# An eight-core graph layer kernel: three GpSimd steps wait for the last scaled U, and the powers of two groups are taken first

**Trace summary.** How to read it: one execution, slowest core, us unless ns; L and a number is a source line. 1 busy time by engine, 2 the same in 40 slices (tenths; PEclk the granted TensorE clock), 3 DMA queues, 4 the chain that set the end, 5 groups by cost and what they waited for, 6 DMA issues and landing times.

```text
span 388.3 us, 7439 instructions; the slowest of 8 cores (383.3 to 388.3 us)
## 1 busy us (share of the span) xinstructions
PE 343.7 (88%) x2634; PEld 329.9 (85%) x2634; DVE 206.4 (53%) x387; ACT 106.9 (28%) x232; POOL 91.3 (24%) x98
## 2 busy tenths in 40 slices
PE   0066766999997999999999999999899999999996
PEld 0065666999987999999999999999799998988885
DVE  0346843694664458448454424122444687887734
ACT  0276554231530000000000000006003575787640
POOL 1021002102302200120303012000735566667220
PEclk9996577899997899999999999999999999999999
DMA  5999999999999899999999975533668061240001
GB/s 157 320 314 323 333 328 336 320 344 327 328 334 332 291 295 281 322 351 277 312 342 341 342 268 164 208 108 130 208 186 293 3 213 43 71 164 2 0 2 56
DMA packets 14869, 90.93 MB, mean 234 GB/s; under 512 B 1776, under 2 KB 2800, under 8 KB 4976
## 3 DMA queue, kind: packets, MB, share of 16 engines
q1 hardware_dynamic: 14832, 90.45, 70.7%
HBM read 89.92 MB, written 0.52 MB: 233 GB/s over the span
## 4 chain that ended last, share of the span: by engine, by line
PE 76%; DMA 14%; DVE 4%; ACT 3%; issue 2%; SPq 1%; DVEq 0%; ACTq 0%
PE ps L760 55%; DMA tiles<-adj 9%; PE ps L884 4%; PE ps L934 3%; PE ps L932 3%; PE ps L933 3%; DMA more_tiles<-adj 3%; DMA xs<-x 2%; PE ps L841 1%; PE ps L751 1%; ACT xs L671 1%; PE ps L801 1%; DVE rsum L502 1%; DVE xsum L490 1%; PE ps L871 1%
## 5 line engine op out<-in xcount | busy, mean ns | idle before, releaser
L760 PE MATMUL ps<-U,tiles 128*128 128x129 f32 (+1 forms) x1696 | 199.9, 279 | 5.0 <-DVE U L557 2.2
L760 PEld LDWEIGHTS ps<-U,tiles 128*128 128x128 f32 x1696 | 196.5, 195 | 6.1 <-issue 5.8
L704 ACT ACTIVATE hi<-tiles 128x1024 fp32r<-128x1024 f32 x16 | 16.6, 1051 | 157.1 <-PE ps L760 147.0
L573 DVE TENSOR_TENSOR acc<-acc,ps 128x258 f32<-128x258 f32 x56 | 23.2, 422 | 62.9 <-PE ps L760 62.7
L422 POOL TENSOR_TENSOR power<-degree,half_neg 128x4 f32<-128x4 f32 x8 | 8.1, 1009 | 153.5 <-DVE degree L523 153.5
L760 PE MATMUL ps<-U,more_tiles 128*128 128x129 f32 (+1 forms) x352 | 41.2, 275 | 0.1
L760 PEld LDWEIGHTS ps<-U,more_tiles 128*128 128x128 f32 x352 | 40.2, 191 | 0.5 <-issue 0.3
L751 PE MATMUL ps<-ident,hY 128*128 128x128 f32 x64 | 10.3, 314 | 27.7 <-ACT hY L666 23.9
L751 PEld LDWEIGHTS ps<-ident,hY 128*128 128x128 f32 x64 | 8.4, 162 | 28.7 <-issue 28.7
L801 PE MATMUL ps<-W1s,turned 128*128 128x128 f32 x128 | 25.3, 379 | 5.5 <-ACT turned L679 5.5
L801 PEld LDWEIGHTS ps<-W1s,turned 128*128 128x128 f32 x128 | 23.7, 286 | 7.2 <-issue 7.2
(11 more groups left out here) (77 smaller groups left out, 355.4 us busy)
## 6 DMA issues: line engine op xcount, KB each, us to landing
tiles<-adj SPq DMA_DIRECT2D x64, 1024.0 KB, 10.7
more_tiles<-adj SPq DMA_DIRECT2D x13, 1024.0 KB, 12.9
xs<-x SPq DMA_DIRECT2D x16, 512.0 KB, 7.8
out<-hY SPq DMA_DIRECT2D x4, 128.0 KB, 1.7
Wl1s<-Wl SPq DMA_DIRECT2D x1, 256.0 KB, 7.0
W1s<-W1t SPq DMA_DIRECT2D x1, 128.0 KB, 3.3
W2s<-W2t SPq DMA_DIRECT2D x1, 128.0 KB, 6.6
b2s<-b SPq DMA_DIRECT2D x1, 128.0 KB, 6.9
```

What stands on the lines that cost most here:

```text
L573: nc.vector.tensor_tensor(acc[:, at, 0:COL_ONE], acc[:, at, 0:COL_ONE], ps[:, 4 + half, 0:2 * UW].rearrange("p (b n) -> p b n", b=2)[:, :, ...
L704: nc.scalar.activation(hi[:, place], half_tile(stay[0], half)[0], ACT.Copy).then_inc(hi_ok, 1)
L760: last = nc.tensor.matmul(ps[:, bank, b * UW + cols.start:b * UW + cols.stop], tile[:, j, at:at + P], operand(j), start=opens and b == 0 a ...
```

**Old kernel.**

| | before |
|---|---|
| time, median of 3 | 388.87 us (388.55 to 389.20) |
| profiled execution, its own time | 389.87 us |
| its span, slowest core (core 0) | 388.3 us |
| spans of the 8 cores | 383.3 to 388.3 us |
| TensorE matmul busy | 343.7 us (88%) |
| VectorE busy | 206.4 us (53%) |
| ScalarE busy | 106.9 us (28%) |
| GpSimd busy | 91.3 us (24%) |
| TensorE's share of the chain that ended last | 76% |
| DMA's share of that chain | 14% |

**Task.**

```python
h = jnp.maximum(_layernorm(x, axis=-1), 0.0)
# layer 0: A = adj + I, d0 = rowsum(A) ** -0.5
h = (h @ W1.T + b1) @ W2.T + b2
x = x + (d0[:, None] * A * d0[None, :]) @ h
h = jnp.maximum(_layernorm(x, axis=-1), 0.0)
# layer 1: d1 = rowsum(adj) ** -0.5 (0 where the row sum is 0)
support = (d1[:, None] * adj * d1[None, :]) @ h
x = x + jax.nn.relu(support @ W + b)
```

**Patch.** Two waits are added on GpSimd. Its three remainders ahead of the last stage move behind the powers of group 7 and wait until all 8 scaled U are there; the two powers of groups 6 and 7 stand together. VectorE takes d1 of group 6 right after that group's last step, and the degrees, d0 and scaling of group 7 each one step earlier. ScalarE takes the squares of group 7 ("sq 7") ahead of the rounded tiles instead of behind three of them. The lists of TensorE and of the loads hold the same steps in the same order, only their line breaks differ, and are left out here.

```diff
 DVE_ORDER (cut)
-degA 6, add 1 5, d0 6, scaleU 6, radd 6, add 4 5, add 1 6, add 6 6, add 3 6, sum 7 7, add 0 6, add 5 6
-add 2 6, fold 7, eadd 7 2, d1 6, add 5 5, degA 7, add 4 4, d0 7, scaleU 7, add 2 5, badd, radd 7, lateadd 0
+degA 6, add 1 5, d0 6, scaleU 6, radd 6, d1 6, add 4 5, add 1 6, add 6 6, add 3 6, sum 7 7, add 0 6, add 5 6
+add 2 6, fold 7, eadd 7 2, degA 7, add 5 5, d0 7, scaleU 7, add 4 4, add 2 5, badd, radd 7, lateadd 0
 ACT_ORDER (cut)
-ucopy 7, sq 6, ohi 0 0, ohi 0 1, ohi 2 0, sq 7, ohi 2 1, b2a 0
+ucopy 7, sq 6, sq 7, ohi 0 0, ohi 0 1, ohi 2 0, ohi 2 1, b2a 0
 POOL_ORDER (cut)
-loop 4, pow0 5, norm 6, pow1 5, pow0 6, loop 5, loop 6
-olo 2 1, pow1 6, olo 2 0, norm 7, olo 0 1, pow0 7, ds 0, loop 7, pow1 7, b2 0, ds 2
+loop 4, pow0 5, norm 6, pow1 5, pow0 6, pow1 6, loop 5
+loop 6, norm 7, pow0 7, pow1 7, olo 2 1, olo 2 0, olo 0 1, ds 0, loop 7, b2 0, ds 2
@@ -421,6 +408,7 @@
                     pool.wait_ge(degA_ok, g + 1)
                     nc.gpsimd.tensor_tensor(power[:, 0], degree[:, 0], half_neg[:, :], ALU.pow).then_inc(power0_ok, 1)
                 if kind == "pow1":
+                    pool.wait_ge(degA_ok, g + 1)
                     nc.gpsimd.tensor_tensor(power[:, 1], degree[:, 1], half_neg[:, :], ALU.pow).then_inc(power1_ok, 1)
@@ -433,6 +421,7 @@
                 if kind == "olo":
                     half = step[2]
                     tile, low_half = half_tile(last_stay(OWN, g)[0], half)
+                    pool.wait_ge(U_ok, GROUPS)
                     pool.wait_ge(hi_ok, nth["ohi", g, half])
                     wait_multiplied(pool, g)
                     nc.gpsimd.tensor_tensor(low_half, tile, hi[:, high_of(g, half)[0]].bitcast(F32), ALU.subtract
```

More of the change, by code:

```diff
@@ L51 @@
 turn 0, hidden 0, turn 1, hidden 1, turn 2, hidden 2, turn 3, hidden 3, turn 4, hidden 4, deg 0, turn 5
[L52 to L60, removed]
+hidden 5, col 0 0, erow 1 0, turn 6, erow 3 0, erow 7 0, erow 4 0, erow 6 0, hidden 6, deg 1, erow 2 0, col 0 1
+col 1 1, turn 7, erow 5 0, erow 2 1, hidden 7, erow 3 1, deg 2, erow 6 1, erow 5 1, erow 3 2, col 0 2, col 1 2
+col 2 2, erow 5 2, erow 7 1, erow 4 1, deg 3, erow 6 2, erow 4 2, col 0 3, col 3 3, col 2 3, row 4 3, col 1 3
+deg 4, row 5 3, col 1 4, col 3 4, col 0 4, row 5 4, col 2 4, deg 5, row 6 3, row 6 4, col 0 5, col 3 5, row 6 5
+col 1 5, deg 6, row 7 3, col 4 5, col 1 6, col 6 6, row 7 4, bprep, col 3 6, row 7 5, row 7 6, col 0 6, col 5 6
+col 2 6, erow 7 2, deg 7, col 5 5, col 4 4, col 2 5, late 0, col 4 6, turn0 0, late 2, proj 0, turn0 2, late 3
+proj 2, turn0 3, late 4, proj 3, turn0 4, late 6, proj 4, turn0 6, late 1, own 0, proj 6, turn0 1, late 5
+proj 1, late 7, turn0 5, own 2, proj 5, own 3, turn0 7, own 4, proj 7, own 6, own 1, own 5, own 7
 """
@@ L67 @@
 eadd 3 2, add 0 2, sum 3 4, add 1 2, sum 3 7, add 2 2, sum 3 5, eadd 5 2, sum 3 6, eadd 7 1, fold 3, eadd 4 1
-degA 3, eadd 6 2, d0 3, scaleU 3, eadd 4 2, d1 3, sum 4 6, add 0 3, add 3 3, sum 4 7, add 2 3, sum 4 5
-sum 4 4, fold 4, degA 4, add 1 3, d0 4, scaleU 4, sum 5 7, radd 4, add 1 4, add 3 4, sum 5 6, d1 4, add 0 4
-sum 5 5, fold 5, add 2 4, sum 6 7, degA 5, d0 5, scaleU 5, add 0 5, radd 5, sum 6 6, d1 5, fold 6, add 3 5
-degA 6, add 1 5, d0 6, scaleU 6, radd 6, add 4 5, add 1 6, add 6 6, add 3 6, sum 7 7, add 0 6, add 5 6
@@ L72 @@
-add 2 6, fold 7, eadd 7 2, d1 6, add 5 5, degA 7, add 4 4, d0 7, scaleU 7, add 2 5, badd, radd 7, lateadd 0
[L73 to L76, removed]
+degA 3, eadd 6 2, d0 3, scaleU 3, eadd 4 2, d1 3, sum 4 6, add 0 3, add 3 3, sum 4 7, add 2 3, sum 4 5, sum 4 4
@@ new lines @@
+fold 4, degA 4, add 1 3, d0 4, scaleU 4, sum 5 7, radd 4, add 1 4, add 3 4, sum 5 6, d1 4, add 0 4, sum 5 5
+fold 5, add 2 4, sum 6 7, degA 5, d0 5, scaleU 5, add 0 5, radd 5, sum 6 6, d1 5, fold 6, add 3 5, degA 6
+add 1 5, d0 6, scaleU 6, radd 6, d1 6, add 4 5, add 1 6, add 6 6, add 3 6, sum 7 7, add 0 6, add 5 6, add 2 6
+fold 7, eadd 7 2, degA 7, add 5 5, d0 7, scaleU 7, add 4 4, add 2 5, badd, radd 7, lateadd 0, olov 0 0, add 4 6
+lateadd 2, x1 0, d1 7, stats2 0, lateadd 3, x1 2, lateadd 4, stats2 2, x1 3, lateadd 6, stats2 3, ylow 0, x1 4
@@ L77 @@
+lateadd 1, stats2 4, ylow 2, x1 6, ylow 3, olov 3 0, lateadd 5, stats2 6, x1 1, lateadd 7, stats2 1, ylow 4
+x1 5, olov 4 0, stats2 5, olov 4 1, ylow 6, olov 6 1, olov 6 0, ylow 1, x1 7, stats2 7, olov 5 0, olov 1 1
+ylow 5, olov 5 1, ylow 7, olov 7 1
 """
 ACT_ORDER = """
-relu0 0, turned0 0, sq 0, relu0 1, ucopy 0, turned0 1, sq 1, ucopy 1, relu0 2, turned0 2, sq 2, relu0 3
-ucopy 2, turned0 3, relu0 4, ucopy 3, turned0 4, sq 3, ucopy 4, relu0 5, turned0 5, ucopy 5, relu0 6, sq 4
-ecopy 1 0, ecopy 3 0, turned0 6, ecopy 7 0, ecopy 4 0, ecopy 6 0, ecopy 2 0, relu0 7, sq 5, ucopy 6, turned0 7
@@ L82 @@
[L82 to L85, removed]
+relu0 0, turned0 0, sq 0, relu0 1, ucopy 0, turned0 1, sq 1, ucopy 1, relu0 2, turned0 2, sq 2, relu0 3, ucopy 2
@@ new lines @@
+turned0 3, relu0 4, ucopy 3, turned0 4, sq 3, ucopy 4, relu0 5, turned0 5, ucopy 5, relu0 6, sq 4, ecopy 1 0
+ecopy 3 0, turned0 6, ecopy 7 0, ecopy 4 0, ecopy 6 0, ecopy 2 0, relu0 7, sq 5, ucopy 6, turned0 7, ecopy 5 0
+ucopy 7, sq 6, sq 7, ohi 0 0, ohi 0 1, ohi 2 0, ohi 2 1, b2a 0, turned 0, b2a 2, turned 2, turned 3, b2a 3
+relu 0, turned 4, b2a 4, yhi 0, relu 2, turned 6, yhi 2, b2a 6, ohi 3 0, relu 3, yhi 3, turned 1, ohi 3 1, b2a 1
+relu 4, b2a 5, turned 5, yhi 4, relu 6, ohi 4 0, yhi 6, ohi 4 1, b2a 7, ohi 6 0, relu 1, ohi 6 1, yhi 1, ohi 1 0
@@ L86 @@
+turned 7, ohi 1 1, ohi 5 0, relu 5, ohi 5 1, yhi 5, ohi 7 0, relu 7, yhi 7, ohi 7 1
 """
@@ L88 @@
 norm 0, norm 1, pow0 0, loop 0, b1b, pow1 0, norm 2, pow0 1, pow1 1, loop 1, norm 3, norm 4, pow0 2, pow1 2
[L89 to L92, removed]
+loop 2, norm 5, pow0 3, loop 3, pow1 3, pow0 4, pow1 4, loop 4, pow0 5, norm 6, pow1 5, pow0 6, pow1 6, loop 5
@@ L93 @@
+loop 6, norm 7, pow0 7, pow1 7, olo 2 1, olo 2 0, olo 0 1, ds 0, loop 7, b2 0, ds 2, b2 2, ds 3, norm2 0, b2 3
+ds 4, norm2 2, b2 4, ds 6, norm2 3, b2 6, ds 1, norm2 4, b2 1, ds 5, olo 3 1, norm2 6, b2 5, ds 7, norm2 1, b2 7
+norm2 5, olo 1 0, norm2 7, olo 7 0
 """
 LOAD_ORDER = """
-x 0, weights, t 0 7 17, x 1, t 0 4 16, t 0 3 15, x 2, t 0 6 14, t 0 1 13, x 3, t 0 5 12, t 0 0 11, t 0 2 10
-x 4, t 3 0 9, t 1 6 8, x 5, t 7 0 7, t 1 3 6, t 1 1 5, t 6 0 4, x 6, t 1 0 3, t 1 5 2, t 1 4 1, t 4 0 0
-t 1 2 17, t 1 7 11, x 7, t 2 2 3, t 2 0 9, t 2 6 7, t 2 3 0, t 5 0 11, t 2 7 4, t 2 1 9, t 2 4 13, t 3 1 5
@@ L99 @@
[L99 to L103, removed]
+x 0, weights, t 0 7 17, x 1, t 0 4 16, t 0 3 15, x 2, t 0 6 14, t 0 1 13, x 3, t 0 5 12, t 0 0 11, t 0 2 10, x 4
@@ new lines @@
+t 3 0 9, t 1 6 8, x 5, t 7 0 7, t 1 3 6, t 1 1 5, t 6 0 4, x 6, t 1 0 3, t 1 5 2, t 1 4 1, t 4 0 0, t 1 2 17
+t 1 7 11, x 7, t 2 2 3, t 2 0 9, t 2 6 7, t 2 3 0, t 5 0 11, t 2 7 4, t 2 1 9, t 2 4 13, t 3 1 5, t 2 5 4
+t 6 1 11, t 5 1 9, t 3 2 13, t 3 3 4, t 5 2 5, t 3 4 11, t 3 7 9, t 3 5 13, t 7 1 10, t 3 6 17, t 4 1 9, t 6 2 3
+t 4 2 5, t 4 4 10, t 4 6 9, t 4 7 3, t 4 3 5, t 4 5 15, t 5 3 4, t 5 4 3, t 5 7 0, t 5 5 5, t 2 4 6, t 5 6 4
+t 6 3 0, t 6 7 1, t 1 7 11, t 6 4 16, t 7 5 3, t 6 6 6, t 6 5 1, t 7 0 0, t 7 3 16, t 2 5 12, t 7 4 1, t 7 6 2
@@ L104 @@
+more, t 5 7 8, t 7 7 6, t 7 2 3, t 3 7 4, xa 0, t 2 7 7, t 0 7 5, t 4 7 10, xa 2, xa 3, t 6 7 12, t 7 5 5, xa 4
+t 7 3 9, xa 6, xa 1, xa 5, xa 7, t 7 1 7
 """
```

**Outcome.** Change in run time: -0.59%.

| | before | after |
|---|---|---|
| time, median of 12 runs each, taken side by side | 389.20 us | 386.89 us |
| ratio after / before, 95% interval | | 0.9941 (0.9924 to 0.9957) |
| profiled execution, its own time | 389.87 us | 387.36 us |
| its span, slowest core | 388.3 us (core 0) | 385.8 us (core 1) |
| wait of TensorE for VectorE's add after 226 us, each of the 8 cores | 1.8 us | none |

What follows compares the result with a forecast made beforehand. The prediction took TensorE to bound the kernel where the change acts: 388.87 us, less the 1.82 us wait, plus 0.1 us near 232 us, gives 387.15 us; it predicted 387.1 us, range 386.4 to 388.2 us.

Steps and rivals of the forecast that it cites:

- The wait that was to go: Late in the kernel, before TensorE's matmuls at 280.27 us: its wait for VectorE's add goes, saving 1.82 us.
- Its cause: VectorE's d1 of group 6, ahead of the add: late through GpSimd's power, then 2.23 us beside the second remainder.
- The size: Whole kernel: 1.82 us saved late, 0.1 us added near 232 us, 388.87 to 387.15 us.
- new delays near 232 us: Near 232 us: one more power, a later loop step and d1 ahead of an add; TensorE might wait about 0.1 us.
- The last U and the remainders: Before the last stage: U at about 280.3 us, three remainders end near 287.4 us, before GpSimd's duty near 290 us.
- The way to a slower kernel: Three back-to-back remainders hold VectorE's bank adds: three waits of up to 1.8 us, 392.5 us; slower given 0.04.

**Why the prediction was right.**

**The wait that was to go: right, and shown.** The prediction took TensorE's one late wait, 1.82 us for VectorE's add that frees a PSUM bank, off the time. All 8 cores had it (1.8 us), none has it after. From the last row-sum matmuls to the end each core went from 114.5 to 112.5 us, while the time went from 389.20 to 386.89 us (ratio 0.9941, 0.9924 to 0.9957). 387.1 us was predicted, 386.89 measured. That the two are so near is in part luck: the prediction took 1.72 us off 388.87 us, and the change took 2.3 us off the 389.20 us that the kernel before took beside it.

**Its cause: right, and both halves were needed.** The add stood behind VectorE's small step d1 of group 6, which was late because GpSimd made its power only after a first remainder, and then was held 2.23 us by a second. Each half was taken away by itself. With the power made early and the remainders left in place, d1 was still held for 1.99 us, but early enough: no wait of TensorE, ratio 0.9953 (0.9939 to 0.9968). With the power as late as before and no remainder beside d1, d1 took 0.18 us: no wait, and 1.9 us less behind the last row sums, ratio 0.9973 (0.9954 to 0.9991). With the power behind two remainders but none beside d1, d1 took 0.18 us as well, but it started so late that TensorE waited 2.2 us, and the kernel took 391.13 us, 1.0066 of the time before (1.0044 to 1.0088). So the hold is the remainder's doing, and lasts until the remainder ends; without it, the power as late as it was makes no wait, but one remainder later it does.

The Trainium skill (page "SBUF — State Buffer", section "Who interferes with whom") has it that a VectorE instruction with two SBUF inputs contends with a GpSimd instruction that reads SBUF, and that the order of issue decides which of two such instructions blocks. The remainders agree: the d1 step took 2.23 and 1.99 us beside them and the scale step 2.13 us, where each takes 0.16 us alone, and 0.42 us as ever for adds with one input in PSUM. GpSimd's power of 128 x 4, which reads SBUF too, does not: near 232 us in the changed kernel a d0 step with two SBUF inputs that started 0.13 us after it took 0.17 us, where the power took 1.01 us. There the measurement decides.

**The size: 0.2 us short.** A wait of 1.82 us was priced at 1.82 us, and 0.1 us was added for new delays near 232 us. What each core gained behind the last row sums is 2.04 us. TensorE's stretch of 160 matmuls shows it: before, 3.82 us, the wait, and 14.54 us came to 20.19 us from first to last; after it, the same 160 matmuls took 18.12 us, also with GpSimd's part of the change alone. The gap cost TensorE some 0.2 us beyond its length: the 32 matmuls ahead of it took 3.82 us, where a unit of 32 in the gapless stretch takes 3.62 us, a fifth of 18.12 us. The added 0.1 us did not appear: the d0 step near 232 us met the power and not the loop step, and took 0.17 us where 1.18 us was feared; only the d1 step met the loop step, for 0.58 us, and from the row sums of group 6 to those of group 7 TensorE took 44.24 or 44.25 us on every core, before and after. The other 0.3 us of the 2.3 us is within the interval, and no run ties it to the change.

**The last U and the remainders: right.** U was forecast at 280.3 us and the remainders' end at 287.4 us; on the slowest core, which started its last row sums 0.5 us earlier than the one of before, they came at 279.92 and 287.16 us, and TensorE waited for neither.

**The way to a slower kernel: not taken, but near.** It had three back-to-back remainders hold VectorE's bank adds, at 392.5 us. The adds were never held. But with the remainders' wait for the last scaled U taken out of the changed kernel, three steps in a row (d0, the scale, the scaling of U) met one remainder each and took 5.74 us instead of 1.01 us; TensorE waited 3.6 us and, on the core whose timeline was read, lost another 1.7 us at the lower clock, and the kernel took 392.49 us, 1.0098 of the time before (1.0065 to 1.0132). That this is near the 392.5 us of the prediction is chance: other steps were held, and the clock was no part of that sum. The prediction did not say what this wait is for. It does not bring the gain, since the power alone does; it keeps the new order of the remainders from a loss.

**The main cause of the outcome:** one VectorE step of 0.16 us, made late by its place in GpSimd's list and stretched to 2.23 us by a remainder beside it, held a PSUM bank and so TensorE for 1.82 us. The change removes both causes, where either would have done, and TensorE's tail is 2.04 us shorter.

**What to carry to other kernels.**

Where a saturated TensorE has a single late wait, look behind the add that frees its bank: a tiny step ahead of it in the same engine's list may be what is late. Keep GpSimd's long SBUF steps away from chains of short VectorE steps with SBUF operands; here one such step lost at most the rest of one long step, but a chain of three lost three. A wait on the long steps, set to the end of the chain, cost nothing here, as GpSimd was still idle for 2.35 us behind them.

**What the runs showed of the hardware.**

- A short wait can cost TensorE its clock, and the price is a step; the figures are from one traced execution of each kernel. After the wait of 1.8 us in the kernel before, all 8 cores show full clock in every stretch of 4 us from 270 to 294 us. After 2.2 us, six of eight cores fell to the lower level for a while and lost about 1.6 us, while two kept full clock. After 3.6 us all eight fell: on five the tail was 117.75 to 118.01 us, on three 119.14 to 119.17 us. So 0.4 us more of waiting (1.8 to 2.2 us) cost 2.1 us of tail on most cores (114.52 to 116.58 us). The Trainium skill (page "TensorE: Matmul & The Clock Gate", section "What's actually happening") has two levels, 1.2 and 2.4 GHz, set by how busy the engine has been; the shares of 0.50 and 1.00 here are those two.
- Single-input steps can be held as well: two TENSOR_SCALAR steps on 128 x 4 with one SBUF input took 2.01 us beside a remainder (in the kernel with the late power and no remainder beside d1), where they took 0.24 us elsewhere. The same page on SBUF of the Trainium skill, same section, counts tensor_scalar among the operations that can take the shared ports; this trace agrees.
- VectorE gets its turn between two remainders that GpSimd runs back to back (with the power made early and the remainders left in place, d1 ended at 274.18 us inside a pair that ran from 271.82 to 276.47 us).
